# Eight-core five-layer kernel: splits and residual of the softmax attention on GpSimd, its expert products in steps 10 and 12, statistics of the expert choice placed elsewhere

### Which function is being tuned?

```python
def _L2_ffn_ref(x, gate_w, gate_b, weight1, weight2):   # expert choice
    logits = jnp.einsum('bsd,ed->bse', x, gate_w) + gate_b
    probs = jax.nn.softmax(logits, axis=1)
    vals, idx = jax.lax.top_k(probs.transpose(0, 2, 1), K)
    ...
def _L3_attn_ref(x, W_qkv, b_qkv, W_proj, b_proj):
    qkv = (x @ W_qkv + b_qkv).reshape(b, n, H, D, 3)
    q, k, v = ...
    att = jax.nn.softmax(jnp.einsum('bhnd,bhmd->bhnm', q, k) * scale, axis=-1)
    out = jnp.einsum('bhnm,bhmd->bhnd', att, v)
    return out @ W_proj + b_proj
def _L3_ffn_ref(x, router_w, router_b, expert_w, expert_b):
    router_probs = jax.nn.softmax(x @ router_w + router_b, axis=-1)
    top_p, top_i = jax.lax.top_k(router_probs, 2)
    top_p = top_p / jnp.sum(top_p, axis=-1, keepdims=True)
    expert_out = jnp.einsum('bnd,edc->bnec', x, expert_w) + expert_b
    ...
t = t + _L2_ffn_ref(_ln_t(t), ...)
t = t + _L3_attn_ref(_ln_t(t), ...)
t = t + _L3_ffn_ref(_ln_t(t), ...)
```

### Which lines change?

In the softmax stage the four casts that split q and k move from VectorE to GpSimd for all images but the first. The projection of the attention's output takes a bank of the scores' ring, ScalarE copies it to SBUF, and GpSimd adds the tokens (VectorE for the last image), where VectorE did the addition from PSUM. The four expert products stand in steps 10 and 12 in place of 9 and 10. In the SiLU stage the square and the small variance operation of the expert choice move from VectorE to GpSimd, and the statistics' steps are placed elsewhere.

```diff
 BIAS_PLACE = (2, 4, 8, 10, 14, 16, 20, 22)
-NORM_PLACE = {B: (6, 6, 6, 6, 6, 9), B + 1: (6, 6, 6, 6, 6, 9)}
+NORM_PLACE = {"early": {"total": 9, "centred": 11, "square": 12, "squares": 14, "power": 17, "normalise": 20},
+              "late": {"total": 6, "centred": 6, "square": 6, "squares": 6, "power": 7, "normalise": 9}}
 STAGES = {"prep": 2, "next": 1, "own": 0, "prev": -1, "past": -2, "older": -3}
...
         return old, M_READ[w, old]
+
+
+def norm_place(st):
+    return NORM_PLACE["early" if "past early" in st.on else "late"]
 def over_stages(body):
...
                                            op0=ALU.mult, op1=ALU.add)
-        elif k == 2:
-            ins = dve.tensor_tensor(self.square[:, :, :], self.centred[:, :, :], self.centred[:, :, :], ALU.mult)
-        elif k == 3:
+        else:
             ins = dve.tensor_reduce(self.squares[:, :], self.square[:, :, :], X, ALU.add)
-        else:
-            ins = dve.tensor_scalar(self.var[:, :], self.squares[:, :], 1.0 / C, 1e-5, ALU.mult, ALU.add)
-        ins.then_inc(self.ln_step if k < 4 else self.var_made, 1)
+        ins.then_inc(self.ln_step, 1)
+
+    def square_centred(self, pool, e):
+        pool.wait_ge(self.ln_step, 4 * e + 2)
+        pool.tensor_tensor(self.square[:, :, :], self.centred[:, :, :], self.centred[:, :, :], ALU.mult).then_inc(
+            self.ln_step, 1)
     def power(self, pool, e, minus_half):
+        pool.wait_ge(self.ln_step, 4 * e + 4)
+        pool.tensor_scalar(self.var[:, :], self.squares[:, :], 1.0 / C, 1e-5, ALU.mult, ALU.add).then_inc(self.var_made, 1)
         pool.wait_ge(self.var_made, e + 1)
...
                             spread_v()
-                    if "past" in st.on and n == (17 if "own" in st.on else 7):
+                    if "past" in st.on and n == norm_place(st)["square"]:
+                        choice.square_centred(pool, st.image("past"))
+                    if "past" in st.on and n == norm_place(st)["power"]:
                         choice.power(pool, st.image("past"), minus_half)
...
                     if "past" in st.on:
-                        *places, last = NORM_PLACE.get(st.ref, (8, 9, 10, 14, 15, 20))
-                        for k, place in enumerate(places):
-                            if n == place:
-                                dve.wait_ge(result_made, e + 1)
-                                choice.variance(dve, e, k)
-                        if n == last:
+                        places = norm_place(st)
+                        if n == places["total"]:
+                            dve.wait_ge(result_made, e + 1)
+                            choice.variance(dve, e, 0)
+                        if n == places["centred"] and "own" not in st.on:
+                            choice.variance(dve, e, 1)
+                        if n == places["squares"]:
+                            choice.variance(dve, e, 3)
+                        if n == places["normalise"]:
                             choice.normalise(dve, e)
...
                             square_cat()
+                    if "past early" in st.on and n == norm_place(st)["centred"]:
+                        choice.variance(dve, e, 1)
+                    if "prev" in st.on:
                         if n == 13:
...
 RING = 8
-S_MISC = {3: ("xlT", "attT"), 4: ("qkv0",), 5: ("qkv1",), 7: ("xl4T",), 8: ("route",),
-          9: ("experts0", "experts1"), 10: ("experts2", "experts3")}
-K_MISC = {2: ("o1",), 4: ("proj",), 11: ("o0",)}
+S_MISC = {3: ("xlT", "attT"), 4: ("proj", "qkv0"), 5: ("qkv1",), 7: ("xl4T",), 8: ("route",),
+          10: ("experts0", "experts1"), 12: ("experts2", "experts3")}
+K_MISC = {2: ("o1",), 11: ("o0",)}
 CHOICE_MISC = {FIRST + 1: {1: ("cP",), 4: ("cQ",), 6: ("cD",), 14: ("cH0", "cH1", "cH2", "cH3")},
...
             eng.tensor_tensor(result[:, :, :], answers[:, :, 0:C], x4[:, :, :], ALU.add).then_inc(result_made, 1)
+
+        def residual(eng, win):
+
+            eng.wait_ge(s_used, win.s_done("proj"))
+            wait(eng, result_made, win.image("prev"))
+            eng.tensor_tensor(x4[:, :, :], projected[:, :, :], tokens[:, win.image("prev"), :, :],
+                              ALU.add).then_inc(x4_made, 1)
         dst = t["t4"].rearrange("(b s) c -> b s c", b=B)
...
                 rest = left[:, :, :, :].rearrange("p a j (h d) -> p (a j h) d", d=D)
+                if q > 0:
+                    pool.wait_ge(s_used, win.s_done("qkv1"))
+                    pool.tensor_copy(both(u, 0), qk).then_inc(split_step, 1)
                 pool.wait_ge(split_step, 4 * q + 1)
...
                 rest = left[:, :, :, :].rearrange("p a j (h d) -> p (a j h) d", d=D)
+                pool.wait_ge(rest_made, 2 * q + 1)
+                if q > 0:
+                    pool.tensor_copy(both(u, 3), rest).then_inc(split_step, 1)
                 pool.wait_ge(split_step, 4 * q + 2)
-                pool.wait_ge(rest_made, 2 * q + 1)
                 pool.tensor_tensor(rest, rest, both(u, 3), ALU.subtract).then_inc(rest_made, 1)
                 if q > 0:
+                    pool.wait_ge(rest_made, 2 * q + 2)
+                    low = left[:, :, :, :].rearrange("p a j (h d) -> p a (j h) d", d=D)
+                    for side, s in ((0, 5), (1, 4)):
+                        pool.tensor_copy(parts[:, u, side, :, :, s, :].rearrange("p j h d -> p (j h) d"),
+                                         low[:, side, :, :]).then_inc(split_step, 1)
                     for s, side in FROM_HIGH[3:]:
...
                 if "prev" in win.on:
+                    if p < B - 1:
+                        residual(pool, win)
                     squared(p, ln2_step, ln2_square, centred2, square2)
...
                         copy_qkv(int(name[-1]))
+                    elif name == "proj":
+                        wait(act, x4_made, p)
+                        take(name, projected[:, :, :].rearrange("p j c -> p (j c)"), tile(name)[:, 0:J * C])
                     elif name == "route":
...
                     arrived(s_used, win.s_done("attT"))
-                    bank = free_bank("proj")
+                    bank = seat("proj")
                     biased(bank[:, 0:J * C], "proj", 0, J * C)
                     for a in range(2):
                         ins = pe.matmul(bank[:, a * 4 * C:(a + 1) * 4 * C], attT[:, a, :],
                                         w_out[:, :, :].rearrange("p r f -> p (r f)"), start=False, stop=True,
                                         skip_group_check=True)
-                    ins.then_inc(k_made, 1)
+                    ins.then_inc(s_made, 1)
                 def route():
...
                                       mid(share[:, half, :], D), ALU.mult).then_inc(k_used, 1)
-                def residual():
-                    wait(dve, result_made, p)
-                    at = bank("proj")[:, 0:J * C]
-                    dve.tensor_tensor(x4[:, :, :].rearrange("p j c -> p (j c)"), at,
-                                      tokens[:, p, :, :].rearrange("p j c -> p (j c)"),
-                                      ALU.add).then_inc(k_used, 1)
-                    dve.wait_ge(k_used, win.k_done("proj"))
-
                 qk = qkv[:, 0:2, :, :].rearrange("p a j (h d) -> p (a j h) d", d=D)
...
                             attended(p, 1)
-                        if m == 8:
-                            residual()
+                        if m == 9 and p == B - 1:
+                            residual(dve, win)
                         if m == 9:
+                            dve.wait_ge(x4_made, p + 1)
                             centre(p, x4[:, :, :], total2, centred2, ln2_step, xl4_made)
...
                             sum_squares(q, square, squares, ln_step, ln_square)
-                        if m == 12:
+                        if m == 12 and q == 0:
                             split_high()
-                        if m == 14:
+                        if m == 14 and q == 0:
                             split_middle()
-                        if m == 18:
+                        if m == 18 and q == 0:
                             split_low()
```

More of the change, by code:

```diff
@@ L1750, in softmax_attention_and_router_layer @@
         attT = sb("attT", [P, 2, P])
+        projected = sb("projected", [P, J, C])
         x4 = sb("x4", [P, J, C])
@@ L1794, in softmax_attention_and_router_layer @@
             sem("peak_step"), sem("shift_max"), sem("shift_step"), sem("shift_made"))
-        att_step, att_made = sem("att_step"), sem("att_made")
+        att_step, x4_made = sem("att_step"), sem("x4_made")
         route_step, logits_less, expo_made, mix_made = (
```

### Where does the old version spend its time?

One profiled execution on the slowest core, in us unless ns is written; L12 is line 12 of the kernel. 1 busy time (PEld: TensorE's weight loads), 2 busy tenths in 40 slices (PEclk: granted clock), 3 DMA queues, 4 the chain that ended last, 5 costly groups with the idle time before them and its releaser, 6 DMA issues.

```text
span 953.2 us, 19274 instructions; the slowest of 8 cores (949.6 to 953.2 us)
## 1 busy us (share of the span) xinstructions
PE 727.0 (76%) x5436; PEld 290.5 (30%) x5436; DVE 696.3 (73%) x1289; ACT 581.7 (61%) x926; POOL 412.1 (43%) x543
## 2 busy tenths in 40 slices
PE   1338278889888988655589989898888989888873
PEld 1323133334434433253124223222222223222221
DVE  6446457888788766653896999898898999888123
ACT  1233059788888789801002777777777868677861
POOL 7420555767767665514121204333435353413231
PEclk9999569879999999965565999999999999999995
DMA  8601163022022020000221020202020200100000
GB/s 248 203 3 33 24 137 65 1 51 51 1 51 46 1 45 2 1 1 1 44 56 12 13 46 11 57 18 56 18 57 18 56 18 23 35 18 12 18 7 6
DMA packets 111776, 37.24 MB, mean 39 GB/s; under 512 B 105964, under 2 KB 108797, under 8 KB 111677
## 3 DMA queue, kind: packets, MB, share of 16 engines
q1 hardware_dynamic: 111083, 35.97, 16.5%
q10 hardware_dynamic: 594, 0.05, 0.0%
HBM read 12.94 MB, written 2.10 MB: 16 GB/s over the span
## 4 chain that ended last, share of the span: by engine, by line
PE 30%; DVE 12%; issue 7%; ACT 3%; POOL 1%; DMA 0%; DVEq 0%; SPq 0%; POOLq 0%; ACTq 0%
PE d_p_o L2098 10%; DVE d_peaks L2253 9%; PE d_p_k L2110 6%; PE d_p_s L2083 6%; PE d_p_s L2178 2%; ACT d_wt L1984 2%; PE d_p_s L2067 1%; PE d_p_s L2148 1%; PE d_p_s L2139 1%; PE d_p_k L820 1%; PE d_p_k L2133 1%; POOL d_rstd L1911 1%; ACT d_answers L1980 0%; DMA d_qkT<-d_parts 0%; DVE d_rank L2357 0%
## 5 line engine op out<-in xcount | busy, mean ns | idle before, releaser
L2253 DVE TENSOR_REDUCE d_peaks<-d_p_k 128x1 f32<-128x512 f32 x512 | 323.1, 683 | 32.9 <-PE d_p_k L2110 30.3
L1984 ACT ACTIVATE d_wt<-d_p_s 128x512 f32<-128x512 f32 x512 | 277.4, 604 | 89.5 <-PE d_p_s L2083 88.2
L2110 PE MATMUL d_p_k<-d_qkT 64*128 64x512 bf16 x512 | 176.6, 405 | 55.8 <-DVE d_peaks L2253 41.0
L2083 PE MATMUL d_p_s<-d_qkT 64*128 64x512 bf16 x512 | 158.0, 384 | 1.4 <-ACT d_wt L1984 0.2
L1116 ACT ACTIVATE b_wt<-b_sq 128x2048 f32<-128x2048 f32 (+3 forms) x96 | 140.7, 1491 | 10.9 <-PE b_p_o L1198 10.1
L2098 PE MATMUL d_p_o<-d_wt,d_v_pad 128*32 128x512 f32 x1024 | 137.4, 608 | 3.8 <-ACT d_o_sb L1989 3.2
L1024 POOL TENSOR_TENSOR b_sq<-b_sq 128x1024 f32<-128x1024 f32 (+1 forms) x64 | 110.7, 1750 | 55.1 <-DVE b_sq L1350 55.1
L1100 ACT ACTIVATE b_sq<-b_p_s 128x1024 f32<-128x1024 f32 (+2 forms) x128 | 93.7, 766 | 37.9 <-PE b_p_s L1185 36.7
L1198 PE MATMUL b_p_o<-b_wt,b_v_pad 128*32 128x512 f32 (+3 forms) x768 | 90.9, 549 | 0.4 <-ACT b_wt L1116 0.4
L1350 DVE TENSOR_TENSOR b_sq<-b_p_s,bc_tri 128x1024 f32<-128x1024 f32 (+1 forms) x64 | 67.8, 1087 | 31.3 <-PE b_p_s L1185 30.5
L1185 PE MATMUL b_p_s<-b_qkT 64*128 64x512 bf16 (+3 forms) x384 | 65.8, 353 | 29.2 <-DVE b_sq L1350 23.5
(11 more groups left out here) (298 smaller groups left out, 1038.3 us busy)
## 6 DMA issues: line engine op xcount, KB each, us to landing
a_w<-in_L_conv_W SPq DMA_DIRECT2D x16, 512.0 KB, 12.7
a_xt<-in_x SPq DMA_DIRECT2D x4, 256.0 KB, 4.8
t<-a_rows SPq DMA_DIRECT2D x4, 256.0 KB, 2.8
b_x_in<-t SPq DMA_DIRECT2D x8, 128.0 KB, 2.8
out<-d_result SPq DMA_DIRECT2D x8, 128.0 KB, 2.5
bc_hankel<-in_pos_ext SPq DMA_DIRECT2D x1, 512.0 KB, 12.0
d_qkT<-d_parts SPq DMA_TRANSPOSE x32, 3.6
bias_whole<-in_b_late SPq DMA_DIRECT2D x1, 456.0 KB, 4.4
```

What stands on the lines that cost most here:

```text
L1984: act.activation(wt[:, n % RING, :], tile(n)[:, :], ACT.Exp, scale=SCALE).then_inc(s_used, 1)
L2083: pe.matmul(seat(n)[:, :].rearrange("p (j t) -> p j t", t=P), qkT[rows, win.slot("own"), 1, kb, h // 2, :], qkT[rows, win.slot("own"), 0, ...
L2110: pe.matmul(free_bank((m, r))[:, :].rearrange("p (j t) -> p j t", t=P), qkT[rows, slot, 0, j, g, :], qkT[rows, slot, 1, half * J // 2:(hal ...
L2253: dve.tensor_reduce(peaks[:, m, r:r + 1], bank((m, r))[:, :], X, ALU.max).then_inc(k_used, 1)
```

### How fast was the old version?

| | before |
|---|---|
| time, median of 3 runs | 956.21 us (955.79 to 957.34) |
| profiled execution, its own time | 954.95 us |
| its span, slowest core | 953.2 us (cores 949.6 to 953.2) |
| PE busy | 727.0 us (76%) |
| DVE busy | 696.3 us (73%) |
| ACT busy | 581.7 us (61%) |
| POOL busy | 412.1 us (43%) |
| full softmax windows | about 52.8 us each from 542 to 806 us of the span |

### What was predicted before the run?

Softmax windows were taken as bound by a chain changing between VectorE and TensorE. Five windows at 1.9 us, about 9.5, plus 2 at the ends, less 2 of costs: 956.2 - 11.5 + 2, about 947 us, between 940 and 955.

### Did it help?

New time over old: 0.9952, so close to no change.

The changed kernel takes 951.61 us (median of 5 runs, 950.16 to 952.46) against 956.21 us. The ratio is 0.9952, with a 95% interval of 0.9940 to 0.9964: 4.6 us faster, half of the 9.2 us forecast. The profiled execution took 952.46 us; its span is 950.9 us.

The account below looks back on a forecast made before the run.

Parts of the forecast that it names:

- Two thirds of the 1.94 us of casts and residual return per window: Full softmax windows: of 1.94 us of casts and residual taken off VectorE, an estimated 1.3 us returns per window.
- The pair of expert products moved into VectorE's router work gives 0.6 us: Softmax windows: one pair, 1.06 us of chain, leaves a step where TensorE is late; 0.6 us back per window.
- The ScalarE copy and the extra seat in the scores' ring: Softmax windows: one more ScalarE copy and one more ring seat cost 0.2 us per window, 1.5 us in all.
- The last image's residual costs 0.5 us: Last image: a ScalarE copy ahead of its residual costs 0.5 us with its hop.
- The SiLU stage gives zero: SiLU stage: VectorE loses about 0.6 us per image, mostly off the path; the last two images' statistics give it back.
- The rival given: VectorE's normalisation waits 2 us per window, ring seat costs 0.5 more: about 962 us; slower by over 0.2%, chance 0.10.

### Why the prediction had the direction right and the size and place wrong

The change made the kernel 4.6 us faster (956.21 to 951.61). Its main causes are two placements. The statistics of the expert choice no longer stand beside GpSimd's large products in the SiLU stage: that stage's part of the change alone, which also puts two small operations on GpSimd, takes the median core from 951.4 to 946.8 us, and the new steps without those two moves shorten the stage from 267.3 to 260.6 us, the moves from there to 258.0. And the expert products stand beside VectorE's router work: with them back in their old steps the median core loses 4.4 us. (The median core is the median span of all cores and runs at a mean granted clock of 0.88 or more; medians of different kernels are uncertain by about 1 us against each other.) The work moved from VectorE to GpSimd in the softmax stage gave nothing and cost something at its end: the kernel without those moves stands at 941.6 us, the changed one at 943.3.

- **"Two thirds of the 1.94 us of casts and residual return per window": failed.** None returned. With the casts put back on VectorE the full windows (all parts of four images in them) took 52.15 us in the mean, against 52.25 with them on GpSimd. With neither casts nor residual moved they took 52.13. Over the last six windows with peaks together it was 310.2, 310.3 and 310.3 us. TensorE sets the pace in the steps where the first two casts stood (pairs of half steps of 2.79 and 3.10 us with and without them), and VectorE now waits 0.15 to 0.32 us before its reductions there. The forecast discounted a third for this; it was the whole. The chain of waits of that one stretch, which was open to reading, had no VectorE instruction in 7.6 us.
- **"The pair of expert products moved into VectorE's router work gives 0.6 us": right.** With splits and residual where they had been, the move took the full windows from 52.79 us in the mean to 52.13, 0.66. With them moved too, it took them from 52.93 to 52.25, 0.68. The five full windows thus carry 2.7 us of the 4.6 that the windows with peaks gained, and the last of these windows, in which nothing is split any more, 1.4 (50.41 to 49.05 us). The products' steps also shortened the very end, from ScalarE's copy of the last image's turned tokens to VectorE's first operation on the experts' answers, from 9.8 to 8.7 us. The ScalarE copy and the extra seat in the scores' ring, 0.2 us per window in the forecast, were not tested apart; all moves together made a full window 0.12 us longer.
- **"The last image's residual costs 0.5 us": right for that copy, and blind to the window before it.** At the end of the kernel the stretch from the last `attT` copy to the residual grew by 0.54 us where TensorE's clock was the same (1.65 to 2.19 us). But in the window in which the last image's scores are made there are no peaks left to hide behind, and it grew from 39.3 to 41.2 us. The products' new steps cost 1.0 of that (40.3 us with nothing moved between engines) and the residual's way over ScalarE and GpSimd 0.9: a ScalarE copy of 0.39 us and an addition of 0.73 us on GpSimd where VectorE had taken 0.42. On six of eight profiled cores a stretch at a granted clock of 0.5 (the 1.2 GHz level) fell into it too and added 1.5 us; the kernel before had that on two. Behind that window the changed kernel took 32.1 us to the end, at a mean clock of 0.60 in the median core, and the kernel with nothing moved between engines 30.7 us at 0.67; 0.54 of the 1.4 us is the copy and its hop, and what lowered the clock was not tested.
- **"The SiLU stage gives zero": failed, and it was the largest term.** The forecast said that VectorE's 0.6 us per image were mostly off the path. From the first to the last score product the stage went from 267.3 to 258.0 us in the median core, and in the quickest from 262.7 to 257.3. The forecast counted the square and the variance at what such operations cost alone, 0.6 us per image. In place they cost much more: the centring took 1.72 us at the median, the square 0.99 and the variance operation 1.18 (0.42, 0.41 and about 0.88 with the new steps alone), while GpSimd was running products of 128x1024 or 128x768. In the image looked at, centring and square each ended 0.3 us after one of GpSimd's products. At full clock an image took 32.99 us with the old steps, 32.07 with the new ones, and 31.74 with square and variance on GpSimd too. The Trainium skill, page "SBUF — State Buffer", section "SBUF: two separate sides", calls the port pair that VectorE and GpSimd share "an exclusive lock, not a bandwidth split", which a VectorE operation with two SBUF inputs and a GpSimd operation hold in turn for their whole length. By that rule, the trace agrees: the two operations with two inputs waited, while a sum with one tensor input beside such a product kept its 0.41 us. No run kept the old steps and took GpSimd's products away, so the lock itself is inferred from these times.
- **"A core's gain is the kernel's gain": not said, but assumed, and it failed.** The median core gained 8 to 9 us (951.4 or 952.3, by the chip, to 943.3), close to the 9.2 forecast, though by luck: its gain came from other places. The metric is the slowest of eight, and the cores drew apart: 949.6 to 953.2 us before, 941.5 to 950.9 after. The slow ones lost the time behind the SiLU stage and ahead of the peaks, at a lower granted clock. Below are that stretch on core 1 and on core 2 of the changed kernel (columns: stretch, us, then busy us of PE, PEld, DVE, ACT, POOL, the clock, DMA):

```profile
385.50:480.10 94.60, 57.21 (x289) 33.28 (x288) 56.50 (x105) 14.80 (x20) 29.59 (x45) 0.63 0.05 12
```

```profile
392.60:490.20 97.60, 60.53 (x289) 36.55 (x288) 56.34 (x104) 14.77 (x20) 29.42 (x45) 0.60 0.05 11
```

The same 289 matmuls took TensorE 3.3 us longer, and the stretch 3.0. Core 2 had also begun the SiLU stage 4.4 us later and spent 2.7 us more in it. In the forecast nothing stood for the spread. Such a long stretch (97.6 us or more) stood on none of the 16 profiled cores of the two kernels with the old steps of the statistics, and on 22 of the 48 of the six with the new ones, so the new steps seem to bring it; why the clock fell on some cores and not on others was not tested.

The rival given, that VectorE would wait 2 us per window for the residual, didn't happen: in full windows there is no such wait, and the half steps of VectorE in which the residual and the normalisation stand took 2.01 and 2.06 us before and after. In the window without peaks VectorE does wait for it (5.9 us), but it has little else to do there.

### What carries over to other kernels?

Before taking work off a busy engine, read the chain of waits in the very steps in which the work stands: a busy share of 90% over the window was worth nothing where the other engine led. Look up what each small operation takes in place rather than what its kind costs elsewhere; a fourfold duration beside another engine's long operation is a gain to be had by moving it a few steps, on the same engine. And where the metric is the slowest of several cores, look at the spans of all of them: a gain in the typical core can still be halved by their drawing apart.

### What did the runs show of the hardware that was not expected?

VectorE's operations on 128x256 f32 with two inputs in SBUF took up to 2.0 us in place of 0.42 while a GpSimd product of 128x1024 ran, so a small operation can be charged nearly the whole of a large one. The variance operation on 128x8, with one tensor input, takes 172 ns behind 420 us of the kernel before, where no product of GpSimd runs, and had a mean of 1034 ns between 200 and 400 us (core 2), where on six images out of seven it took 1.17 to 1.18 us beside a product of 128x768:

```profile
L754 DVE TENSOR_SCALAR c_var<-c_squares 128x8 f32<-128x8 f32 x7 | 7.2, 1034 | 0.7
```

So one input doesn't always protect, though the sums over 128x256 kept their 0.40 us beside the same products. The Trainium skill, in "GPSIMD Engine Reference", section "Specifications", names VectorE's two-port modes beside two SBUF inputs as what contends with GpSimd; by that page's rule the trace agrees, if the operation ran in such a mode, which no row here shows. The casts of 128x512 took GpSimd 0.61 us where VectorE took 0.44 and 0.48.
